# Sixteen products that nothing reads, at the start of a four-layer attention kernel

### What does this kernel compute?

```python
def _L0_xattn_ref(x_c, x_s, Wn, bn, Wm, bm, Wl, bl, Wo, bo):
    Mn = _conv1x1(Wn, bn, _inorm(x_c))      # W (64x64) @ x (64x256) + b
    Mm = _conv1x1(Wm, bm, _inorm(x_s))
    A = softmax(einsum('bct,bcs->bts', Mn, Mm), axis=-1)   # 256x256 per sequence
    Ml = _conv1x1(Wl, bl, x_s)
    Mo = einsum('bcs,bts->bct', Ml, A)
    return _conv1x1(Wo, bo, Mo) + x_c
x = _L0_xattn_ref(x, ctx_2048, ...)
x = _L1_xattn_ref(x, ctx_2048, ...)
x = _L2_xattn_ref(ctx_2048, x, mask_BxS2_ik0, ...)
x = _L3_xattn_ref(x, ctx_2048, mask_Bx1xSxS2_ff0, ...)
```

### Which lines change?

TensorE gets a helper that issues n products of the zeroed or filled tile `l0_wol` with itself (128x128 each) into the bank that the first values will overwrite. It is called with six ahead of the wait for the first loads, with four after the first `prepare`, and with six after the first `project`. The first call waits for VectorE's zeroing of the tile. No other line changes.

```diff
             def _(pe):
+                def idle_products(n):
+
+                    for _ in range(n):
+                        nc.tensor.matmul(b_o0[:, 0:P], l0_wol[:, :], l0_wol[:, :], start=True, stop=True)
+
+                pe.wait_ge(zeroed, 1)
+                idle_products(6)
                 pe.wait_ge(early_in, 16 * len(loads))
...
                 def trip(i):
                     if is_first(i):
                         prepare(i, 0)
+                        idle_products(4)
                         pe.wait_ge(blocks_in, 16 * 2 * BT)
                         project(i, 0)
+                        idle_products(6)
                         scores(i, 0)
                         project(i, 1)
                         scores(i, 1)
```

### What did one profiled run look like?

One profiled execution on the slowest core, in us unless ns is written; L12 is line 12 of the kernel. 1 busy time (PEld: TensorE's weight loads), 2 busy tenths in 40 slices (PEclk: granted clock), 3 DMA queues, 4 the chain that ended last, 5 costly groups with the idle time before them and its releaser, 6 DMA issues.

```text
span 373.5 us, 9971 instructions
## 1 busy us (share of the span) xinstructions
PE 331.1 (89%) x3856; PEld 259.8 (70%) x3856; DVE 226.5 (61%) x476; ACT 180.1 (48%) x466; POOL 110.8 (30%) x177
## 2 busy tenths in 40 slices
PE   4789996899959999999997899999999989888852
PEld 3578885799947777877875788888856655455531
DVE  5288887445533586766777220000357899999985
ACT  2555654245523766666865423124365653555320
POOL 3010033000012434224442050000255666557420
PEclk9999999999988999999999899999999999999995
DMA  4911179022501110011000000000000001000000
GB/s 133 351 35 60 28 211 212 0 58 57 143 0 43 45 46 32 14 46 43 0 3 2 2 14 16 0 0 14 16 14 18 2 17 43 2 14 14 16 16 28
DMA packets 25841, 16.84 MB, mean 45 GB/s; under 512 B 16080, under 2 KB 24272, under 8 KB 25808
## 3 DMA queue, kind: packets, MB, share of 16 engines
q1 hardware_dynamic: 25808, 16.38, 16.2%
HBM read 9.03 MB, written 1.05 MB: 27 GB/s over the span
## 4 chain that ended last, share of the span: by engine, by line
PE 44%; DVE 16%; issue 5%; ACT 2%; POOL 1%; DVEq 0%; POOLq 0%; ACTq 0%
PE psum L1301 7%; PE psum L1316 7%; PE psum L1188 5%; PE psum L1141 4%; DVE sc L1734 4%; PE psum L1205 4%; DVE rsum L1744 3%; PE psum L1161 3%; PE psum L1179 2%; PE psum L1350 2%; PE psum L1220 2%; DVE res L1752 2%; PE psum L1154 2%; DVE nmax L1738 2%; DVE res L1764 2%
## 5 line engine op out<-in xcount | busy, mean ns | idle before, releaser
L1099 POOL TENSOR_TENSOR sc<-sc,nmax 128x512 f32<-128x512 f32 x32 | 33.9, 1059 | 76.3 <-DVE nmax L1738 76.3
L1589 ACT ACTIVATE sc<-sc 128x512 f32<-128x512 f32 x32 | 20.2, 631 | 43.4 <-POOL sc L1099 43.3
L1360 PEld LDWEIGHTS psum<-ident,sc 128*128 128x128 f32 x128 | 14.0, 140 | 30.4 <-ACT sc L1589 26.4
L1350 PE MATMUL psum<-k3z,qz 128*128 128x512 f32 x64 | 33.4, 609 | 0.5
L1651 DVE TENSOR_REDUCE nmax<-psum 128x8 f32<-128x1024 f32 x16 | 19.6, 1224 | 23.0 <-PE psum L1179 23.0
L1799 DVE TENSOR_TENSOR x_tok<-psum,x_tok 128x256 f32<-128x256 f32 (+1 forms) x8 | 3.4, 424 | 45.7 <-PE psum L1316 45.7
L1565 ACT ACTIVATE gT<-psum,columns 128x256 f32<-128x256 f32 x32 | 13.4, 470 | 33.4 <-PE psum L1301 33.4
L1495 ACT COPY pT<-psum 128x512 f32<-128x512 f32 x32 | 18.7, 585 | 22.2 <-PE psum L1188 22.1
L1301 PE MATMUL psum<-yT,mlp_w 128*128 128x256 f32 (+1 forms) x128 | 28.6, 379 | 0.0
L1316 PE MATMUL psum<-mlp_w,gT 128*128 128x256 f32 x128 | 28.4, 379 | 0.0
L1360 PE MATMUL psum<-ident,sc 128*128 128x128 f32 x128 | 19.8, 277 | 9.4 <-ACT pT L1595 9.4
(11 more groups left out here) (166 smaller groups left out, 755.5 us busy)
## 6 DMA issues: line engine op xcount, KB each, us to landing
mlp_w<-in_mlp_w SPq DMA_DIRECT2D x2, 1024.0 KB, 8.8
ring<-hT SPq DMA_DIRECT2D x8, 256.0 KB, 2.4
squares<-in_squares SPq DMA_DIRECT2D x1, 1536.0 KB, 10.7
x_ring<-in_x SPq DMA_DIRECT2D x8, 128.0 KB, 2.2
c_ring<-in_ctx SPq DMA_DIRECT2D x8, 128.0 KB, 2.4
l_weights<-in_l_weights SPq DMA_DIRECT2D x1, 1024.0 KB, 5.4
c_ring<-hT SPq DMA_DIRECT2D x8, 128.0 KB, 2.3
x_ring<-hT SPq DMA_DIRECT2D x8, 128.0 KB, 2.3
```

The source lines that it names most:

```text
L1099: nc.gpsimd.tensor_tensor(s, s, spread(nmax[:, k % UT, :], 2, S), ALU.add).then_inc(s3_less_max[k % UT], 1)
L1350: nc.tensor.matmul(b_s3[k % 2][:, :], qz[:, u, m, b, :, :], k3z[:, u, b, :, :], start=True, stop=True)\
L1360: last = nc.tensor.transpose(b_p3T[:, h * P:(h + 1) * P], sc[:, k % UT, h, :], ident[:, :])
L1589: nc.scalar.activation(sc[:, k % UT, :, :], sc[:, k % UT, :, :], ACT.Exp).then_inc(p3_made[k % UT], 1)
```

### What were the times without the change?

| | before |
|---|---|
| median of three runs | 377.11 us (376.65 to 377.62) |
| profiled execution, its own time | 375.59 us |
| span of that execution | 373.5 us |
| mean granted TensorE clock | 0.974 |
| TensorE busy | 331.1 us (89%) |
| VectorE busy | 226.5 us (61%) |
| ScalarE busy | 180.1 us (48%) |
| GpSimd busy | 110.8 us (30%) |
| TensorE busy from 0 to 9.3 us | 4.10 us |
| TensorE busy from 9.3 to 18.7 us | 7.46 us |
| TensorE busy from 18.7 to 28 us | 8.37 us |
| share of the DMA engines from 9.3 to 18.7 us | 1.05 |

### Did it help?

The edit hardly moved the run time (+0.49%).

The kernel became slower. Over 13 executions each, the median went from 377.44 us to 379.36 us (375.78 to 378.56 before, 377.36 to 380.51 after): a ratio of 1.0049 with a 95% interval of 1.003 to 1.0068, or 1.9 us (1.1 to 2.6 by the interval).

What follows compares the result with a forecast made beforehand. The load of the second trip's x was taken to bound the kernel: 1.5 us saved less 1.5 us of longer VectorE wait gives 0, so no change at 377.0 us, range 375.9 to 378.0.

Steps and rivals of the forecast that it cites:

- what happens at the load: Second trip's x, landing at 19.42 us: VectorE's wait grows from 1.20 to about 2.7 us and the projection stays.
- the saving of the first 17 us: First trip's scores and projection: exponentials and turns come about 1.5 us sooner, 0.95 from first scores and perhaps 0.5 behind.
- the products cost little where they stand: Sixteen added products early on TensorE: six take 1.6 us, four 1.1 us, in waiting time; last six may overhang 0.1 us.
- the step that dismissed the slow pace: Second trip's first projection: no slow pace expected, since after a 2.98 us pause the same projection still took 0.70 us.
- this very way of ending slower: TensorE pauses 2.5 to 3 us before second trip's projection, falls to slow pace, pays about 1.7 us; slower 0.11.

### Why was the prediction wrong?

**The main cause.** The added products brought TensorE 2.40 us sooner to the first load that it had to wait for, the second trip's x. The load did not come sooner, so TensorE stood still for 3.44 us instead of 0.64. In that pause its granted clock fell to half, and it worked the next 5.8 us at the slow pace, which cost 2.15 us. Within the noise, that is the measured 1.9 us (1.1 to 2.6). Filling that pause with twelve further products brought the time back to that of the kernel before (1.0009 times, 0.9988 to 1.003), and a pause of 3.47 us without any added product brought the slow pace too: the pause is the cause. The 2.15 us come from the one traced execution; that the others lost their time in the same way is inferred from their mean clock, which is at most 0.967 in all 13 and was 0.970 or above in 15 of 24 before.

**Right: what happens at the load.** The forecast was that the saving of the first 17 us would be held back by the load of the second trip's x, so that nothing of it would reach the end. It was: VectorE's wait grew from 1.20 to 4.29 us and the projection did not start sooner (23.08 us against 22.68). With that load moved ahead of the largest weight set, the same sixteen products made the kernel 2.8 us shorter by the medians (374.88 against 377.64 us with only the load moved), and about 1.5 us in executions of like mean clock.

**Right in the main: the products cost little where they stand.** The forecast had them run in time in which TensorE waits. Two sizes were off. It took four records for four products and put six at the slow pace at 1.6 us; they took 2.93 us, since one float32 product makes two records. So the first real product started at 3.92 us and not at 3.71, and the first projection at 8.50 and not at 8.28, which the load swallowed. And the saving was put at about 1.5 us, with the fast pace there by 11.85 us, counted from the first scores on. The fast pace was there at 5.43 us, the first projections ran at it as well, so that the first scores started 0.72 us sooner (11.13 us against 11.85), and the saving was 2.40. The mis-sized saving matters. The forecast's own terms, a wait of 0.64 us and a saving of 1.5, give a pause of 2.14 us, although it speaks of 2.5 to 3; with the measured saving they give 3.04, and 0.40 us came on top because the load landed later in this execution.

**Wrong: the step that dismissed the slow pace.** The forecast named this very way of ending slower, at 378.8 us, with 1.7 us for the fall of the pace, a size for which it gave no row (it measured 2.15). It set that way aside because "after a pause of 2.98 us the same projection still took 0.70 us". One row of one execution was taken for a rule, and that row was luck: it stands in the fastest execution of the kernel before that is known (375.59 us, 37 others from 375.78 us up). In the traces of the five other kernels that were run, the first layer's last projection follows a pause of 2.98 us (three of them) or 3.41 us (two), and the slow pace came every time: in the projection itself in three (1.22, 1.09 and 0.84 us), and after about 1 us of fast work in two. And the trace of the kernel before held a counterexample, at its end, in TensorE's timeline:

```profile
360.48 1.13 PE L1392 MATMUL psum<-squares,attT 128*128 128x256 f32 x4
...
365.38 2.08 PE L1392 MATMUL psum<-squares,attT 128*128 128x256 f32 x4 [3.16 <-DVE attT L1746]
```

The same four records take 1.13 us after work and 2.08 us after a pause of 3.16 us. With the saving sized at 2.40 us the pause would have been put at 3.04 us, between the 2.98 us that stayed fast and the 3.16 us that did not, so this trace could not rule the fall out. From what length on a pause brings the slow pace stays open.

The Trainium skill, "TensorE: Matmul & The Clock Gate", Part 1, says that the half-rate clock is the default, that TensorE returns to it after idleness, and that the hardware's watching runs free of the kernel, so that the same kernel changes pace at different points in different executions. The traces agree as far as they go: a granted clock of 0.54 in the 6 us after the 3.44 us pause, and pauses of 2.98 us that ended either way, though in different kernels, since none was traced twice.

### What carries over to other kernels?

Work that nothing reads can bring TensorE to its fast pace before the first real product, but here it paid only once what TensorE next waits for was ready sooner as well: look for the first load behind the saving and move it, or the saving turns into a pause. A longer pause can cost more than the lost saving, because the pace can fall with it; fill it or remove it. Before setting aside a fall of the pace, read every long pause of the trace and the pace behind it, not one of them, and ask whether the traced execution is a usual one.

### What did the runs show of the hardware that was not expected?

- The slow pace need not begin where the pause ends. After pauses of 2.98 and 3.47 us TensorE worked on for about 1 us at the fast pace (0.70 and 0.59 us for the two projections) and then took 0.91 and 0.94 us for transposes that take 0.60.
- Equal pauses end differently. The six traces are of six kernels, one execution each. A pause of 2.08 or 2.09 us near the end (359 us before, 357 to 364 us in the others), alike in all six traces, was followed by transposes in 0.63 us and values in 0.44 us in the kernel before, and by values in 0.67 us in the five others.
- The mean granted clock of an execution tells how much of it the record puts at half clock; single stretches read 1.00 or 0.50. Its median was 0.970 for the kernel before (24 executions, 15 of them at 0.970 or above), 0.964 for the kernel after (13 executions, none above 0.967) and 0.970 again with the pause filled (12 executions). As time at half clock, an estimate by 2 x (1 - clock) x span, that is about 22.5 us before and 27 us after.
- The granted clock in the windows view reads 1.00 for the first 9.3 us of the kernel before, although its products take 1.06 us there and 0.59 to 0.61 later. The slow pace at the start shows only in the durations.
- The same start need not bring the fast pace at the same time. The three traces with the sixteen products run the same work on TensorE up to the first projection. In two of them the fast pace was there at 5.43 us; in the one with the load moved ahead it came only with the first projection at 8.90 us, and the four products before it took 1.91 us instead of 1.06.
